# The second products of the expert layers: one fp32 pass in place of three fp16 passes

### What is the reference?

```python
x = x + L0_gnn(layernorm(x), adj)   # attention over the graph: softmax(leaky(s1+s2) + log(adj)) @ (x W)
x = x + L0_ffn(layernorm(x))        # a shared expert and 8 private experts, top 2 by softmax, 512 hidden
x = x + L1_gnn(layernorm(x), adj)   # gated graph convolution
x = x + L1_ffn(layernorm(x))        # 8 experts, top 2, 256 hidden

# the part that the change touches, for one expert:
h = gelu(x @ W1 + b1)               # first product
y = h @ W2 + b2                     # second product
```

### Which lines change?

The second product takes the gelu output and the second matrices in fp32, one matmul per 128 tokens. ScalarE makes one fp32 tile per step; VectorE's subtraction and its semaphore are gone. The second matrices are loaded whole and unsplit (the shared one in the setup, those of the two layers after the last piece of the first matrices), so 14 of 27 pieces are left to prepare. The output is no longer scaled by 256, so the one-hot columns that bring in the bias hold 1/256; the bias passes stay in fp16.

```diff
-    PIECE = [(1, "s", 0), (2, "s", 0)] + [(1, "p", e) for e in range(E)] + [(1, "q", e) for e in range(0, E, EPP)]
-    PIECE += [(1, "g", 0)] + [(2, "p", e) for e in range(E)] + [(2, "q", e) for e in range(0, E, EPP)]
+    PIECE = [("s", 0)] + [("p", e) for e in range(E)] + [("q", e) for e in range(0, E, EPP)] + [("g", 0)]
...
             yield q, ("up", q)
-            if q and q - 1 not in flush_after:
-                yield q, ("low", q - 1)
-            if q in flush_after:
-                yield q, ("low", q)
...
-        w2s_h, w2s_l = sb("w2s_h", [P, SH, P], F16), sb("w2s_l", [P, SH, P], F16)
-        w2_h = [sb("w2p_h", [P, E, K0, P], F16), sb("w2_h", [P, E, K1, P], F16)]
-        w2_l = [sb("w2p_l", [P, E, K0, P], F16), sb("w2_l", [P, E, K1, P], F16)]
+        w2s = sb("w2s", [P, SH, P])
+        w2 = [sb("w2p", [P, E, K0, P]), sb("w2", [P, E, K1, P])]
...
-        h32 = [sb(f"h32_{k}", [P, BLK]) for k in range(2)]
-        hhi = [sb(f"hhi_{k}", [P, BLK], F16) for k in range(4)]
-        hlo = [sb(f"hlo_{k}", [P, BLK], F16) for k in range(4)]
+        hid = [sb(f"hid_{k}", [P, BLK]) for k in range(4)]
...
+                sp.dma_start(w2s[:], W2s.rearrange("(k p) d -> p k d", p=P)).then_inc(w2_in["S"], 16)
...
                     weight_piece(b)
+                    if b == PIECES - 1:
+                        for layer, w in ((0, W2p), (1, W2)):
+                            sp.dma_start(w2[layer][:], w.rearrange("e (k p) d -> p e k d", p=P)).then_inc(w2_in[layer], 16)
...
                 if name == "up":
-                    n, k = STEP[b]
                     act.wait_ge(up, b + 1)
-                    need(act, h_low, b - 1)
-                    act.activation(h32[b % 2][:], ps_h[b % 3][:], ACT.Gelu, scale=1.0 / WSCALE)
                     need(act, down, b - 3)
-                    act.activation(hhi[b % 4][:], ps_h[b % 3][:], ACT.Gelu, scale=1.0 / WSCALE).then_inc(gelu, 1)
+                    act.activation(hid[b % 4][:], ps_h[b % 3][:], ACT.Gelu, scale=1.0 / WSCALE).then_inc(gelu, 1)
...
-                if name == "low":
-                    dve.wait_ge(gelu, b + 1)
-                    need(dve, down, b - 3)
-                    dve.tensor_tensor(hlo[b % 4][:], h32[b % 2][:], hhi[b % 4][:], ALU.subtract).then_inc(h_low, 1)
...
-                pe.wait_ge(h_low, q + 1)
+                pe.wait_ge(gelu, q + 1)
...
-                            pe.matmul(o, ones[0:BR, :], brow[:, B2S:B2S + D], start=c == 0, stop=False,
+                            pe.matmul(o, part_of[0:BR, :], brow[:, B2S:B2S + D], start=c == 0, stop=False,
...
-                        wh, wl = w2s_h[:, k, :], w2s_l[:, k, :]
+                        w = w2s[:, k, :]
...
-                        wh = w2_h[u[1]][:, bass.ds(e, 1), k, :].rearrange("p e d -> p (e d)")
-                        wl = w2_l[u[1]][:, bass.ds(e, 1), k, :].rearrange("p e d -> p (e d)")
-                    pe.matmul(o, hhi[q % 4][:, t], wh, start=False, stop=False, skip_group_check=True)
-                    pe.matmul(o, hlo[q % 4][:, t], wh, start=False, stop=False, skip_group_check=True)
-                    ins = pe.matmul(o, hhi[q % 4][:, t], wl, start=False, stop=last, skip_group_check=True)
+                        w = w2[u[1]][:, bass.ds(experts[n][c * P // T], 1), k, :].rearrange("p e d -> p (e d)")
+                    ins = pe.matmul(o, hid[q % 4][:, t], w, start=False, stop=last, skip_group_check=True)
```

More of the change, by code:

```diff
@@ L97, in mk_adj_ffn_kernel @@
     EPP = C // K1
-    PIECE = [(1, "s", 0), (2, "s", 0)] + [(1, "p", e) for e in range(E)] + [(1, "q", e) for e in range(0, E, EPP)]
-    PIECE += [(1, "g", 0)] + [(2, "p", e) for e in range(E)] + [(2, "q", e) for e in range(0, E, EPP)]
+    PIECE = [("s", 0)] + [("p", e) for e in range(E)] + [("q", e) for e in range(0, E, EPP)] + [("g", 0)]
     PIECES = len(PIECE)
-    FIRSTS = [n for n in range(PIECES) if PIECE[n][0] == 1]
     SEQ, ROUTES, units_in, jobs_in, outs_in, route_in = [], [], [], [], [], []
@@ L360, in mk_adj_ffn_kernel @@
         brow = sb("brow", [BR, 3 * D], F16)
+        part_of = sb("part_of", [BR, P], F16)
         brow_f = xt_b[0][0:BR].rearrange("p c h d -> p (c h d)").bitcast(F32)[:, 0:3 * D]
@@ L448, in mk_adj_ffn_kernel @@
         xs_in = sems("xs_in", 4)
-        up, gelu, h_low, down, y_out, y_add = (sem(n) for n in ("up", "gelu", "h_low", "down", "y_out", "y_add"))
+        up, gelu, down, y_out, y_add = (sem(n) for n in ("up", "gelu", "down", "y_out", "y_add"))
         ys_stored = sems("ys_stored", 3)
-        e_add, stored = sem("e_add"), sem("stored")
+        e_add, stored, parts = sem("e_add"), sem("stored"), sem("parts")
+        w2_in = {kind: sem(f"w2_in_{kind}") for kind in ("S", 0, 1)}
         SMALL_IN, ROWS_IN, CONSTS = 5, 6, 13 + 2 * E
@@ L456, in loads @@
         def loads(n):
-            return {"g": 3, "q": EPP}.get(PIECE[n][1], 1)
+            return {"g": 3, "q": EPP}.get(PIECE[n][0], 1)
         STAGED = [16 * sum(loads(m) for m in range(n % STAGES, n + 1, STAGES)) for n in range(PIECES)]
@@ L499, in halves @@
         def halves(n):
-            w, kind, e = PIECE[n]
+            kind, e = PIECE[n]
             if kind == "g":
@@ L504, in halves @@
             if kind == "s":
-                return (w1s_h[:], w1s_l[:]) if w == 1 else (w2s_h[:], w2s_l[:])
-            both_h, both_l = (w1_h, w1_l) if w == 1 else (w2_h, w2_l)
+                return w1s_h[:], w1s_l[:]
             if kind == "p":
-                return both_h[0][:, e], both_l[0][:, e]
-            return tuple(r[1][:, e:e + EPP].rearrange("p e k f -> p (e k) f") for r in (both_h, both_l))
+                return w1_h[0][:, e], w1_l[0][:, e]
+            return tuple(r[1][:, e:e + EPP].rearrange("p e k f -> p (e k) f") for r in (w1_h, w1_l))
         def prepared(n):
[L513 to L516, removed]
+            bank = (*ps_h, *ps_y)[n % 5][:].rearrange("p (c d) -> p c d", c=C)
+            return bank[:, 0:3] if PIECE[n][0] == "g" else bank
         def bias_row(n):
-            return ysb[0:1, FIRSTS.index(n) % LASTS]
+            return ysb[0:1, n % LASTS]
         block = ctx.enter_context(nc.Block())
@@ L538, in weight_piece @@
                     sp.wait_ge(w_lo, n - STAGES + 1)
[L539 to L550, removed]
+                need(sp, w_rel, n - LASTS + 1)
                 if kind == "g":
@@ L554, in weight_piece @@
                     sp.dma_start(bias_row(n)[:, WT * D:(WT + 1) * D], b_t.rearrange("(u d) -> u d", u=1))\
-                      .then_inc(bias_in[i % LASTS], 16)
+                      .then_inc(bias_in[n % LASTS], 16)
                     return
@@ L566, in weight_piece @@
                     src = b1[e:e + EPP].rearrange("(u e) f -> u (e f)", u=1)
-                sp.dma_start(bias_row(n), src).then_inc(bias_in[i % LASTS], 16)
+                sp.dma_start(bias_row(n), src).then_inc(bias_in[n % LASTS], 16)
             def setup():
@@ L647, in _ @@
                     if b == 1:
-                        sp.wait_ge(w_rel, len(FIRSTS))
+                        sp.wait_ge(w_rel, PIECES)
                     need(sp, b_het, b - 1)
@@ L677, in _ @@
             pool.memset(brow_f, 0.0).then_inc(zeroed, 1)
+            pool.memset(part_of[:], 1.0 / WSCALE).then_inc(parts, 1)
             pool.memset(ident[:], 0.0).then_inc(consts, 1)
@@ L758, in weight_hi @@
             def weight_hi(n):
[L759 to L762, removed]
+                act.wait_ge(w_rel, n + 1)
                 act.activation(halves(n)[0], prepared(n), ACT.Copy, scale=WSCALE).then_inc(w_hi, 1)
@@ L830, in _ @@
                     need(act, ys_stored[f % 3], 16 * (f // 3))
-                    act.activation(ysb[:, f % 3], ps_y[b % 2][:], ACT.Copy, scale=1.0 / WSCALE).then_inc(y_out, 1)
+                    act.activation(ysb[:, f % 3], ps_y[b % 2][:], ACT.Copy).then_inc(y_out, 1)
         @block.vector
@@ L1065, in give_slots @@
                 dve.tensor_copy(texp_i[:, r, 0:nt], texp_f[:, 0:nt])
-                dve.tensor_scalar(is_of[:, r, 0:nt], texp_f[:, 0:nt], row_no[:], None, ALU.is_equal).then_inc(r_slot, 1)
+                dve.tensor_scalar(is_of[:, r, 0:nt], texp_f[:, 0:nt], row_no[:], 1.0 / WSCALE,
+                                  ALU.is_equal, ALU.mult).then_inc(r_slot, 1)
                 if layer == 0:
@@ L1134, in _ @@
                     dve.wait_ge(down, LAST[b] + 1)
-                    dve.scalar_tensor_tensor(xb, ps_y[b % 2][:].rearrange("p (c d) -> p c d", c=C), 1.0 / WSCALE, xb,
+                    dve.scalar_tensor_tensor(xb, ps_y[b % 2][:].rearrange("p (c d) -> p c d", c=C), 1.0, xb,
                                              ALU.mult, ALU.add).then_inc(y_add, 1)
-                if name == "low":
-                    dve.wait_ge(gelu, b + 1)
-                    need(dve, down, b - 3)
-                    dve.tensor_tensor(hlo[b % 4][:], h32[b % 2][:], hhi[b % 4][:], ALU.subtract).then_inc(h_low, 1)
                 if name == "store":
@@ L1168, in weight_rel @@
```

(28 more changed lines are left out.)

### What did one profiled run look like?

How to read it: one execution, slowest core, us unless ns; L and a number is a source line. 1 busy time by engine, 2 the same in 40 slices (tenths; PEclk the granted TensorE clock), 3 DMA queues, 4 the chain that set the end, 5 groups by cost and what they waited for, 6 DMA issues and landing times.

```text
span 1059.0 us, 27360 instructions
## 1 busy us (share of the span) xinstructions
PE 775.0 (73%) x9002; PEld 628.3 (59%) x9002; DVE 672.1 (63%) x2131; ACT 565.0 (53%) x1021; POOL 632.1 (60%) x616
## 2 busy tenths in 40 slices
PE   6877669899998987898897887679608968208700
PEld 2435547788787775787776677567607756207500
DVE  3668988797778876876786656857565555204311
ACT  1226556677776765586666566558515755105400
POOL 2010471268711687488833878567877777777775
PEclk9968789999999999899899998889768988659955
DMA  3294246454531343465453545369428588329532
GB/s 102 81 257 133 78 114 143 86 129 111 110 81 43 74 96 86 94 109 109 110 107 66 116 111 111 81 106 187 111 69 165 129 171 176 102 70 166 154 83 69
DMA packets 256884, 119.04 MB, mean 112 GB/s; under 512 B 163396, under 2 KB 247401, under 8 KB 256758
## 3 DMA queue, kind: packets, MB, share of 16 engines
q1 hardware_dynamic: 240374, 83.71, 38.2%
q0 software_dynamic: 16384, 33.59, 11.5%
HBM read 32.30 MB, written 51.38 MB: 79 GB/s over the span
## 4 chain that ended last, share of the span: by engine, by line
POOL 40%; PE 22%; issue 16%; DVE 14%; DMA 5%; ACT 3%; SPq 1%; POOLq 0%; DVEq 0%; ACTq 0%
POOL xs L715 19%; POOL gy L730 17%; PE ps_y L1308 3%; PE ps_h L1269 3%; DVE hlo L1140 3%; PE ps_y L1310 2%; PE ps_y L1309 2%; DMA xs_t<-xs 2%; PE ps_h L1271 2%; PE ps_h L1270 2%; PE ps_h L1181 1%; POOL rs_b L705 1%; DMA xs<-xhl,slot_u 1%; PE ps_h L1180 1%; PE ps_s L1153 1%
## 5 line engine op out<-in xcount | busy, mean ns | idle before, releaser
L730 POOL DMA_INDIRECT gy<-ys,slot_u x256 | 267.2, 1044 | 128.1 <-issue 73.3
L1140 DVE TENSOR_TENSOR hlo<-h,hhi 128x512 f16<-128x512 f32 x304 | 207.9, 689 | 181.5 <-ACT hhi L826 180.5
L715 POOL DMA_INDIRECT xs<-xhl,slot_u x256 | 271.8, 1062 | 75.7 <-issue 75.2
L824 ACT ACTIVATE h<-ps_h 128x512 f32<-128x512 f32 x304 | 182.7, 601 | 243.5 <-PE ps_h L1271 157.7
L826 ACT ACTIVATE hhi<-ps_h 128x512 f16<-128x512 f32 x304 | 182.6, 601 | 0.0
L1308 PE MATMUL ps_y<-w2p_h,hhi 128*128 x640 | 133.2, 226 | 26.0 <-DVE hlo L1140 25.3
L1269 PE MATMUL ps_h<-xs_t,w1p_h 128*128 128x128 f16 x640 | 135.8, 231 | 12.6 <-DMA xs_t<-xs 5.3
L1269 PE MATMUL ps_h<-xs_t,w_h 128*128 128x128 f16 x320 | 74.0, 239 | 83.6 <-DMA xs_t<-xs 71.0
L1270 PE MATMUL ps_h<-xs_t,w1p_h 128*128 128x128 f16 x640 | 133.6, 227 | 0.0
L1309 PE MATMUL ps_y<-w2p_h,hlo 128*128 x640 | 133.4, 226 | 0.0
L1271 PE MATMUL ps_h<-xs_t,w1p_l 128*128 128x128 f16 x640 | 133.3, 227 | 0.0
(11 more groups left out here) (256 smaller groups left out, 2203.3 us busy)
## 6 DMA issues: line engine op xcount, KB each, us to landing
ys<-ysb SPq DMA_DIRECT2D x80, 256.0 KB
xs<-adj_b SPq DMA_DIRECT2D x9, 1024.0 KB, 6.0
X<-in_x SPq DMA_DIRECT2D x16, 256.0 KB, 3.3
xs<-xhl,slot_u POOLq DMA_INDIRECT x256, 2.2
gy<-ys,slot_u POOLq DMA_INDIRECT x256
result<-X SPq DMA_DIRECT2D x16, 256.0 KB
adj_a<-in_adj SPq DMA_DIRECT2D x16, 128.0 KB, 2.3
adj_b<-in_adj SPq DMA_DIRECT2D x32, 64.0 KB
```

What stands on the lines that cost most here:

```text
L715: pool.indirect_dma_start(xs_d[r % XS], bass.IndirectOffsetOnAxis(ap=slot_u[:, r, k, j:j + 1], axis=0), xhl_of(layer, START[layer, g] + j ...
L730: pool.indirect_dma_start(gy[:, n % 2, k, c, :], None, ys_d[layer, GROUP_OF[layer][b]], bass.IndirectOffsetOnAxis(ap=slot_u[:, r, k, c0 + ...
L824: act.activation(h32[b % 2][:], ps_h[b % 3][:], ACT.Gelu, scale=1.0 / WSCALE)
L1140: dve.tensor_tensor(hlo[b % 4][:], h32[b % 2][:], hhi[b % 4][:], ALU.subtract).then_inc(h_low, 1)
```

### How long did it take before?

| what | us |
| --- | --- |
| time, median of 3 runs | 1066.39 (1063.65 to 1068.38) |
| profiled execution: time, span of its profile | 1060.87, 1059.0 |
| TensorE matmul busy | 775.0 (73%) |
| TensorE weight load busy | 628.3 (59%) |
| VectorE busy | 672.1 (63%) |
| GpSimd busy | 632.1 (60%) |
| ScalarE busy | 565.0 (53%) |

### Did it help?

The kernel now needs 4.8% less time.

The changed kernel takes 1016.23 us, the median of 4 runs (1005.25 to 1017.10), against 1067.39 us for the kernel before on the same chips: a ratio of 0.952 (95% interval 0.948 to 0.956), so 51 us faster. The profiled execution took 1017.10 us with a span of 1015.2 us; the two profiled executions lie 43.8 us apart (1059.0 and 1015.2 us of span). Of three kernels further down some runs lie over 1.5% above the fastest run of the same kernel (two of ten with fp32 and the split put back, one of four with the waits alone, one of four with the short pieces), and the times given for these three are medians of their other runs.

What follows compares the result with a forecast made beforehand. Bounds: four engines coupled by order in the dense stretch, GpSimd's indirect transfers over the whole span. Terms: +29 (fp32) - 44 (subtraction, gelu, splitting) - 7 (VectorE's freed time) = -22 us, so 1044 us, range 1015 to 1077.

Steps and rivals of the forecast that it cites:

- VectorE's time off the chain: Dense stretch: with 208 us of VectorE time off the chain, steps queued behind the subtraction come sooner, another 7 us gained.
- the late stretches: Stretches where GpSimd leads: should hardly move, since the change leaves its indirect transfers alone.
- The share of 36% for transfers on the chain: Whole span: GpSimd's indirect transfers rule, with 18.7% and 17.0% of the chain that ended last; the change leaves them alone.
- fp32 on TensorE: Second product: an fp32 product costs 1.42 times as much, so its 69 us on the chain become about 98, +29 us.
- The subtraction's and the second gelu's place on the chain: On the chain: removing the subtraction saves 26 us and the second gelu an estimated 10 us.
- The ramp: Ramp at the start: no longer splitting the second matrices saves an estimated 8 us.

Runs made afterwards that it cites:

- fp32 and the split put back: Changed kernel with the second gelu, VectorE's subtraction and the second product's wait for it put back: 1070.9 us, ratio 1.005 to the kernel before.
- the waits alone: Changed kernel with only VectorE's 304 waits for gelu put back, no operation behind them: 1015.3 us, ratio 0.959 to the kernel before.
- the short pieces: Changed kernel with three 80-column scalar_tensor_tensor at each of the subtraction's 304 places, no engine waiting for them: 1036.7 us, ratio 0.975 to the kernel before.

### Why was the prediction right in direction and wrong in size?

The forecast was 1044 us, with a range from 1015 to 1077; measured were 1016.2 us against 1067.4. The direction was right, the gain more than twice the forecast.

The main cause of the outcome is VectorE's subtraction, by its bare presence. With the 304 subtractions alone put back in VectorE's order, on constant tiles and with no engine waiting for them, the changed kernel took 1061.9 us: 45.7 of the 51 us were gone (by ratios to the kernel before, 0.997 against 0.952). With VectorE's waits for gelu put back and no operation, it took 1015.3 us, so it is the operation, not its wait.

Below, steps are the 304 steps of 128 hidden values, numbered in ScalarE's order, and the stretches between them are read from the profiled executions.

- **VectorE's time off the chain, forecast 7 us: this is the step that failed; it measured 45.7.** The forecast said that the late stretches, where GpSimd leads, should hardly move, as GpSimd's transfers are untouched. They gained most: 37.5 us between steps 128 and 272. There GpSimd's transfers hold 46% of the chain of work that ended last and issue 18%, and the subtraction lengthened two things. GpSimd's own instructions took 317.6 us before and 297.5 after, and its waits for others 64 and 47 us. With the subtraction alone put back the stretch is 36.0 us longer than in the change: 24.9 us are GpSimd's own instructions, and some 11 its waits. With three short operations in the place of the subtraction, which keep VectorE as long but lengthen GpSimd's transfers less, GpSimd's instructions gave back 16.0 us, the waits nothing, and the stretch 13.5. So the cost goes both ways, and in this stretch, which holds 36 of the 45 us, about two thirds go through GpSimd's length. Over the whole kernel the two were not told apart: with the short operations it took 1036.7 us, 25 less than with the subtraction and 20 more than the change, but some 10 of those 25 lie before step 8, and the start of step 8 differs by as much among all the kernels that place the whole loads as the change does.
- **The rows named the leader but not what makes it slow.** The share of 36% for transfers on the chain was read as fixed. Their mean of 1044 and 1062 ns held time lost beside VectorE; it fell to 989 and 1007 ns. The Trainium skill, SBUF — State Buffer, section "SBUF: two separate sides", says that VectorE and GpSimd take turns at a shared pair of ports, and that a VectorE operation with two inputs in SBUF can lock out a GpSimd operation that reads SBUF for the whole instruction. The traces agree that such operations lengthen GpSimd's, but do not show a block throughout: with the subtraction alone put back, 68 transfers met that 689 ns operation and no other; the 46 that began while it ran lasted 1062 ns in the mean and 998 in the median, the 22 that had begun before it 963 and 962, against 959 undisturbed. No run here shows the ports themselves, and why the short operations, which have two such inputs as well, lengthen the transfers less was not tried.
- **fp32 on TensorE, forecast +29 us on the path: the price per product was about right, the sum was not; it measured about 6.** Four fp32 products take 0.99 us where twelve fp16 passes take 0.67, 1.48 times as much, and the forecast had 1.42. The clean comparison is fp32 with the whole loads issued later against three fp16 passes without subtraction and second gelu: 882.5 us from step 8 to the end against 876.9. In the dense stretch, steps 8 to 112, the rates alone would add 33 us; TensorE's busy time rose by 8.3 and the stretch by 5.7 (237.9 us against 232.2). Between steps 128 and 272 nothing was added (421.1 against 421.2). Scaling the chain's share of those lines took it for granted that they would stay on the path, but between steps 128 and 272 the path runs through GpSimd; why TensorE's time in the dense stretch rose so little stays open.
- **The subtraction's and the second gelu's place on the chain, forecast -36 us: mis-sized.** With both put back and waited for, the kernel took 1070.9 us; with the subtraction alone and not waited for, 1061.9. So being waited for, and the second gelu, were worth 9 us; the second gelu put back alone cost 7 us.
- **The ramp, forecast -8 us: right for the preparation, wrong for the change.** Step 8 started 8.8 us later than before (134.7 us against 125.9). The two whole loads, 3 MB, went out ahead of the first transposing load, and TensorE waited 14.1 us for it. The forecast had no term for this. With them issued later the kernel took 999.4 us, some 16 us less, and step 8 started 7.4 us earlier than in a kernel that still splits the second matrices.

That the time still falls into the forecast's range, by 1 us, is luck: the gain from the subtraction was far larger and the price of fp32 far smaller than forecast, and the placing of the loads, which the forecast had at nothing, took some 16 us back.

### What carries over to other kernels?

An engine's share of the chain of waits is not a fixed cost: ask what runs beside it and lengthens it, as VectorE's subtraction did to GpSimd's transfers here, and count an operation that is off the chain by what it takes from the engine that leads. Where one engine leads a stretch by the chain, sort every term of a forecast for that stretch by whether it changes that engine's busy time, its gaps or its waits. In this kernel 3 MB of loads put on one queue in the ramp delayed what stood behind them, by some 10 us on the queue; issue such loads behind the transfers that the ramp waits for.

### What did the runs show of the hardware?

From the starts and durations in four traces (before, the change, the change with the subtraction put back, and with short operations in its place), GpSimd's 512 indirect transfers sort by whether a VectorE operation runs at the same time:

```
kernel                          mean of all, ns   meeting no VectorE operation: count, mean ns   longest, ns
before                          1053              157, 959                                       2632
after                            998              249, 959                                       1708
subtraction put back            1059              162, 959                                       2626
short pieces put back           1020              148, 958                                       1947
```

Undisturbed, a transfer takes 958 or 959 ns in all four; the whole difference comes from those that meet VectorE. The table alone does not say which causes which, since a longer transfer also has more time to meet an operation; that the operation lengthens the transfers is shown by putting the subtraction back. The other surprise is that the time between two indirect transfers shown as issue, some 0.3 us, is time in which GpSimd can work: with 256 memsets of 123 ns (median) added to the change, GpSimd's busy time rose by 29.6 us, its issue gaps shrank by 27.6, and the kernel stayed at 1015.5 us.
